# Attention unrolled with causal widths; scan stages with a lagging state sum, more state buffers in the image's place, and x projection and dt in two halves

## The diff under test

In a scan stage the image, which lies in SBUF as `xT`, is given up: its place holds the states H, now with 4 pairs of buffers, and G has 6 pairs. For layer 1 the image is written to DRAM first; after either scan stage it comes back in eight pieces. The sum over the states on TensorE lags by one or two steps by a table. The addition of an iteration's sum moves from after step 2 to the middle of step 3. The x projection, its turn and dt run as two halves of 256 columns on different columns and rows of TensorE, and the preparation of the next chunk is spread over other steps. Keeping the last states moves from VectorE to ScalarE in layer 0. In layer 1 GpSimd makes 6 of the 16 diagonals, where it was 5. The attention has no loops and its own widths for each tanh; its row bias is read in place, its mask covers 128 columns, and the tanh buffers are cleared once at the start of the stage.

```diff
-NA, NHS, NGS, NCS = 6, 3, 3, 4
+NA, NHS, NGS, NCS = 6, 4, 6, 4
+LAG = (1, 1, 1, 2, 2, 1, 1, 1, 1, 1, 2, 1, 2, 1, 2, 1)
...
-        H = whole("H").rearrange("p (n t) -> p n t", t=T)
-        G = whole("G").rearrange("p (n t) -> p n t", t=T)
+        H = xT[:, :].rearrange("p (n t) -> p n t", t=T)
+        G = arena[:, starts["H"]:starts["H"] + 2 * NGS * T].rearrange("p (n t) -> p n t", t=T)
...
-            return n % 2 == 1 if p == 0 else ly == 1 and n in (0, 7, 9, 11, 13)
+            return n % 2 == 1 if p == 0 else ly == 1 and n in (0, 1, 9, 13, 14, 15)
...
# x projection (dt in the same way)
-                    src, dst = order(ly, kx, cx, h), ps[0:XR, M0, :]
-                    m = e.matmul(dst, w["wx"][:, st.kw, h, :], src, start=(h == 0), stop=(h == 1))
+                    src = order(ly, kx, cx, h)
+                    for r in range(2):
+                        dst = ps[CR * r:CR * r + XR, M0, 0:T // 2]
...
+                            half = src[:, T // 2 * r:T // 2 * r + T // 2]
+                        m = e.matmul(dst, w["wx"][:, st.kw, h, :], half, start=(h == 0), stop=(h == 1))
...
# TensorE's order in a scan stage
-                        if n >= 2:
-                            s.ysum(ly, st, n - 2)
-                        elif st.it:
-                            s.ysum(ly, its[st.it - 1], n + NS - 2)
+                        to = st.it * NS + n - 1 - LAG[n]
+                        while summed < to:
+                            s.ysum(ly, its[summed // NS], summed % NS)
+                            summed += 1
...
# ScalarE, layer 0 (and VectorE no more)
+                if st.last:
+                    return
+                e.wait_ge(scan_done, 2 * i + 2)
+                x = 2 * (i % NHS)
+                e.activation(carry[:, st.k, 2 * n:2 * n + 2], H[:, x:x + 2, T - 1], ACT.Copy).then_inc(carried, 1)
...
# VectorE's order
+                        if st.it and n == 3:
+                            s.keep_y(ly, its[st.it - 1])
                         s.scan(ly, st, n, 1)
-                        if st.it and n == 2:
-                            s.keep_y(ly, its[st.it - 1])
...
# SyncE
+                    if ly == 1:
+                        e.dma_start(source, xT[:]).then_inc(x_kept, 16)
+                        e.wait_ge(x_kept, b * 16 + 16)
...
                     Sync(e).run(ly)
                     barrier(e, b * (NSTG + 2) + (2 + 3 * ly))
+                    for c in range(NCH):
+                        e.dma_start(xT[:, c * T:c * T + T], source[:, c * T:c * T + T]).then_inc(x_back[c], 16)
...
# attention
+            def width(s, u, c):
+
+                return min(s.N, s.row0 + I8 * (4 * c + u) + I8 - s.off)
...
+        for blk in range(L // P):
+            seen = P * (blk + 1)
+            half = seen if seen <= PASS else T * -(-seen // (2 * T))
+            for off in range(0, seen, half):
+                N = min(half, seen - off)
...
-                            e.activation(tanh[(4 * u + c) % NT][:, 0:N], a_g[:, off:off + N], ACT.Tanh,
-                                         bias=row_bias[:, 4 * c + u:4 * c + u + 1]).then_inc(th_done, 1)
+                        n, f = a.width(u, c), A16 * a.blk + 4 * c + u
+                        e.activation(tanh[(4 * u + c) % NT][:, 0:n], a_g[:, a.off:a.off + n], ACT.Tanh,
+                                     bias=f_bias[:, f:f + 1]).then_inc(th_done, 1)
...
-                        d = scores[:, N - T:N]
-                        e.tensor_tensor(d, d, before[:, ds(3 * P - r * P, T)], ALU.mult).then_inc(m_done, 1)
+                    d = scores[:, a.N - P:a.N]
+                    e.affine_select(out=d, in_=d, compare_op=ALU.is_gt, fill=0.0, base=0,
+                                    pattern=[[-1, P]], channel_multiplier=1).then_inc(m_done, 1)
```

More of the change, by code:

```diff
@@ L166, in program @@
         s_store = sem("result_stored", False)
+        x_kept = sem("image_kept_in_dram", False)
+        x_back = [sem(f"image_back{c}", False) for c in range(NCH)]
         scan_sems = []
@@ L202, in program, with attn_sem @@
         tk_ps, tk_rdy = sem("tokens_in_psum"), sem("tokens_ready")
[L203 to L206, removed]
+        attn_sems = []
+        def attn_sem(name):
+            s = sem(name, False)
+            attn_sems.append(s)
+            return s
+        cleared = attn_sem("tanh_buffers_cleared")
+        th_done, sc_mm = attn_sem("tanh_done"), attn_sem("tanh_group_read")
+        e_done, m_done = attn_sem("scores_exp"), attn_sem("scores_masked")
+        t_ps, t_sb, o_mm = attn_sem("scores_turned"), attn_sem("turned_copied"), attn_sem("turned_read")
+        den_s, att_s, at_ps, at_add = (attn_sem("denominator"), attn_sem("attended_scaled"), attn_sem("attended_turned"),
+                                       attn_sem("attended_added"))
         lg_ps, lg_rdy = sem("logits_in_psum"), sem("logits_ready")
@@ L331, in dt @@
                 e, w = s.e, lay[ly]
+                e.wait_ge(cr_done, st.p + 1)
                 for h in range(2):
[L333 to L336, removed]
+                    for r in range(2):
+                        m = e.matmul(ps[:, M0 + r, T // 2 * h:T // 2 * h + T // 2], w["wdt"][CR * r + 32:CR * r + XR, st.kw, h * P:h * P + P],
+                                     cr[CR * r + 32:CR * r + XR, :], start=True, stop=True)
+                m.then_inc(dt_done, 1)
             def turn_du(s, st, prepped):
@@ L369, in inputs, with skipped @@
                 m.then_inc(b_ready, 1)
-            def skipped(s, ly, st):
+            def skipped(s, st):
                 e, k, c = s.e, st.k, st.c
-                if ly == 1 and k < 2:
+                if k < 2:
                     for h in range(2):
@@ L452, in diagonal, with abs_relu @@
                 i.then_inc(d_act, 1)
-            def abs_relu(s, ly, st):
+            def abs_relu(s, ly, st, h):
                 e, p = s.e, st.p
[L456 to L464, removed]
+                bias = lay[ly]["dtb"][:, st.kw, h:h + 1]
+                e.wait_ge(dt_done, p + 1)
+                if h == 0 and p:
+                    e.wait_ge(delta_done, p)
+                if h == 0 and p >= 2:
+                    e.wait_ge(rep_done, 64 * (p - 1))
+                raw = ps[:, M0:M0 + 2, T // 2 * h:T // 2 * h + T // 2]
+                e.activation(tmp[:, h, :].rearrange("p (r t) -> p r t", r=2), raw, ACT.Abs, bias=bias)
+                e.activation(delta[:, p % 2, h, :].rearrange("p (r t) -> p r t", r=2), raw, ACT.Relu, bias=bias).then_inc(ar_done, 1)
             def exp(s, st):
@@ L506, in run @@
                 s.copy_rows(its[0])
+                s.abs_relu(ly, its[0], 0)
+                s.abs_relu(ly, its[0], 1)
                 s.copy_b(its[0])
[L508 removed]
                 s.exp(its[0])
@@ L533, in run @@
                             s.decays(ly, nx, n + 2 - NS)
-                        if nx and n == 9:
+                        if ly == 0 and n:
+                            s.keep_state(st, n - 1)
+                        elif ly == 0 and st.it:
+                            s.keep_state(its[st.it - 1], NS - 1)
+                        if late and n == 0:
+                            s.abs_relu(ly, late, 1)
+                        if late and n == 1:
+                            s.exp(late)
+                        if late and n == 2:
+                            s.copy_b(late)
+                            s.log(late)
+                        if late and n == 3:
+                            s.square(late, st.it + 1)
+                        if nx and n == 11:
                             s.copy_du(nx)
-                        if prep and n == 11:
+                        if prep and n == 13:
                             s.copy_rows(prep)
[L538 to L543, removed]
                         if prep and n == 15:
-                            s.log(prep)
-                            s.square(prep, st.it + 2)
+                            s.abs_relu(ly, prep, 0)
                         made = built(ly, its, st, n)
@@ L693, in run @@
                     prep = coming(its, st, 1)
-                    if prep:
-                        s.small(prep)
                     for n in range(NS):
                         s.weigh(st, n)
-                        if nx and n == 3:
+                        if prep and n == 3:
+                            s.small(prep)
+                        if nx and n == 6:
                             s.inputs(ly, nx)
@@ L740, in run @@
                 s.spread(ly, its[0])
-                if its[1].opens:
-                    s.send_c(ly, its[1])
                 for st in its:
+                    nx = coming(its, st, 1)
                     for q in range(NQ):
                         s.load_c(st, q)
[L746 to L749, removed]
+                        if nx and q == 0:
+                            s.send_c(ly, nx)
+                        if nx and q == 6:
+                            s.spread(ly, nx)
         def of(q, n, per):
```

(117 more changed lines are left out.)

193 lines of the change are left out of this document (68 added, 125 removed).

## The program it belongs to

```python
# layers 0 and 1, in each of four directions (row order, column order, and both reversed)
x_dbl = x_flat @ w_xproj                       # 8 + 16 + 16 columns: dt ranks, B, C
delta = softplus(dts @ w_dt + delta_bias)
def step(h, inp):                              # h: 256 channels x 16 states
    h = h * exp(d_i[..., None] * A) + (d_i * u_i)[..., None] * b_i[:, None, :]
    y = einsum('gdn,gn->gd', h, c_i)
# layer 2, position i over positions j < i
score[i, j] = w2 . tanh(W1[:D]^T x_i + W1[D:]^T x_j + b1) + b2
x_i = x_i + sum_j exp(score[i, j]) x_j / (sum_j exp(score[i, j]) + 1e-10)
```

## Baseline

| | value |
|---|---|
| time, median of 3 | 20120.46 us |
| the profiled execution, its time | 20132.21 us |
| its span in the trace | 20130.4 us |
| TensorE matmul busy | 16154.8 us (80%) |
| VectorE busy | 12469.6 us (62%) |
| ScalarE busy | 14277.2 us (71%) |
| GpSimd busy | 11187.4 us (56%) |

### Profiler output for the unedited kernel

How to read it: one execution, slowest core, us unless ns; L and a number is a source line. 1 busy time by engine, 2 the same in 40 slices (tenths; PEclk the granted TensorE clock), 3 DMA queues, 4 the chain that set the end, 5 groups by cost and what they waited for, 6 DMA issues and landing times. The chain is left out here.

```text
span 20130.4 us, 708368 instructions
## 1 busy us (share of the span) xinstructions
PE 16154.8 (80%) x314884; PEld 8223.1 (41%) x314884; DVE 12469.6 (62%) x15168; ACT 14277.2 (71%) x22263; POOL 11187.4 (56%) x5731
## 2 busy tenths in 40 slices
PE   8888888667888888766888888766788888866666
PEld 4554443223554444223454444322455444422232
DVE  8997886104997888201898788510599788810132
ACT  5666776996665777898666677799666577789732
POOL 6995895002995889000898689400499589800000
PEclk9999999888999999888999999888899999988877
DMA  1111221000111222000111122100111122200023
GB/s 52 58 57 42 62 69 39 0 0 27 60 58 40 63 66 67 2 0 9 54 59 48 54 62 67 29 0 0 38 58 58 39 65 67 57 0 0 22 88 113
DMA packets 491538, 881.29 MB, mean 44 GB/s; under 512 B 106272, under 2 KB 107944, under 8 KB 485040
## 3 DMA queue, kind: packets, MB, share of 16 engines
q1 hardware_dynamic: 488624, 837.99, 13.8%
HBM read 639.47 MB, written 30.41 MB: 33 GB/s over the span
## 5 line engine op out<-in xcount | busy, mean ns | idle before, releaser
L680 POOL TENSOR_TENSOR arena<-arena 128x1024 f32<-128x1024 f32 x4096 | 9578.2, 2370 | 816.9 <-DVE arena L578 364.6
L578 DVE TENSOR_TENSOR_SCAN arena<-arena,ps 128x512 f32<-128x512 f32 x7168 | 8730.4, 1265 | 1067.8 <-issue 431.6
L501 ACT ACTIVATE arena<-arena,na 128x512 f32<-128x512 f32 x8192 | 5673.8, 719 | 2356.2 <-DVE arena L578 2304.0
L367 PEld LDWEIGHTS ps<-arena 64*64 64x64 f32 x262144 | 4509.4, 142 | 4075.1 <-DVE arena L578 2121.3
L391 PE MATMUL ps<-arena,pair 128*64 128x512 f32 x16384 | 4916.5, 664 | 1054.8 <-DVE ypad L607 632.5
L367 PE MATMUL ps<-arena 64*64 64x64 f32 x262144 | 5081.3, 229 | 363.7 <-DVE arena L578 285.4
L1201 ACT ACTIVATE arena<-V,row_bias 128x2048 f32<-128x2048 f32 (+3 forms) x3072 | 4535.6, 1564 | 135.1 <-PE ps L1136 124.6
L1136 PE MATMUL ps<-arena,w2pick 128*32 128x512 f32 x18432 | 2578.0, 702 | 1501.9 <-ACT arena L1210 937.7
L1256 POOL TENSOR_TENSOR arena<-arena,before 128x512 f32<-128x512 f32 x128 | 148.3, 1159 | 5436.2 <-ACT arena L1210 5436.2
L1235 DVE COPY arena<-ps 128x512 f32<-128x512 f32 x576 | 384.3, 688 | 4075.9 <-PE ps L1153 4075.4
L1136 PEld LDWEIGHTS ps<-arena,w2pick 128*32 128x32 f32 x18432 | 602.6, 124 | 3213.6 <-issue 2145.3
(11 more groups left out here) (210 smaller groups left out, 10751.1 us busy)
## 6 DMA issues: line engine op xcount, KB each, us to landing
arena<-c_rows_dram SPq DMA_DIRECT2D x4096, 128.0 KB
arena<-arena SPq DMA_DIRECT2D x640, 256.0 KB
arena<-in_u_dram SPq DMA_DIRECT2D x64, 1024.0 KB, 7.4
xT<-residual_dram SPq DMA_DIRECT2D x12, 2048.0 KB, 7.8
residual_dram<-xT SPq DMA_DIRECT2D x8, 2048.0 KB, 6.3
xT<-in_xT_dram SPq DMA_DIRECT2D x4, 2048.0 KB, 8.2
out_dram<-xT SPq DMA_DIRECT2D x4, 2048.0 KB, 6.3
c_rows_dram<-arena SPq DMA_DIRECT2D x320, 16.0 KB, 1.5
```

Of the source, the lines that this page charges most:

```text
L367: m = e.matmul(b[HP * x:HP * x + HP, u, at:at + HP], duT[HP * r:HP * r + HP, it % 2, j, g * HP:g * HP + HP], D[HP * r:HP * r + HP, 2 * q + ...
L501: e.activation(decay[:, j % NA, :], turned(d) if st.turn_b else d, ACT.Exp, scale=w["na"][:, st.kw, g, q:q + 1]).then_inc(a_ready, 1)
L578: e.tensor_tensor_scan(H[:, 2 * (i % NHS) + h, :], decay[:, j % NA, :], b_pair(i)[:, h, :], first, ALU.mult, ALU.add).then_inc(scan_done, 1)
L680: e.tensor_tensor(G[:, 2 * (i % NGS):2 * (i % NGS) + 2, :], H[:, 2 * (i % NHS):2 * (i % NHS) + 2, :], c.to_broadcast([P, 2, T]), ALU.mult) ...
```

## On the chip

Run time went down by 7.4%.

The kernel after takes 18632.88 us (median of 3 runs, 18613.17 to 18635.63), the kernel before 20120.46 us. The ratio is 0.9259, with a 95% interval of 0.9238 to 0.9280: 7.4% faster, some 1490 us, where 860 us were predicted. The span of the profiled execution fell from 20130.4 to 18633.9 us, by 1496.5 us.

What follows compares the result with a forecast made beforehand. The prediction took attention as bound by ScalarE's tanh and the scan stages as paced by GpSimd, VectorE close behind. Gains of 450 + 260 + 220 - 70 = 860 us gave 19260 us, between 19060 and 19520 in 8 of 10 cases.

Steps and rivals of the forecast that it cites:

- Layer 1's scan stage, forecast 260 us: Layer 1's scan iterations: buffers and lag remove most GpSimd idle time, less 0.6 us for the sixth diagonal; 2 us for 128 iterations.
- an iteration takes 48.2 us: Layer 1's scan stage: one iteration's length before the change, with GpSimd idle for about 3 us of it.
- Attention by fewer tanh columns, forecast 430 us of tanh: Attention: causal widths cut 1.18 to 1.05 million columns per partition at 0.83 ns each, giving back 107 us an image.
- What else attention gains: Attention: shorter exps and dropped row bias copies add 10 us, clearing buffers costs a few; about 450 us with tanh, four images.
- bound by ScalarE: Attention: ScalarE is the limit, busy for 845.5 of 900 us, nearly all of it tanh.
- Layer 0's scan stage, forecast 220 us: Layer 0's scan iterations: GpSimd busy for 556 of 600 us, some 43 us an iteration; 1.7 of 3 idle us come back.
- The mechanism: Scan stages: the sum waits for the addition, filling three G buffers; six G, four H and the lag remove most waiting.
- The halves of x projection and dt unload TensorE, which isn't what ends the waits.: Scan stages: splitting these matmuls lightens TensorE but does not end GpSimd's waits; no gain was counted for it.
- Costs, forecast 70 us: Around the scan stages: unhidden image store, eight reloads with a first-piece wait, longer drains; 15 to 20 us an image.
- The way to end slower: Scan stages: new order makes TensorE or ScalarE wait each iteration, 256 iterations 4 us longer, about 20760 us; slower: chance 0.04.

## Review

### Why the prediction missed: the right direction, 630 us too little

The change made the kernel faster, as forecast, but the forecast gain was 860 us and the measured one about 1490, so that 18632.88 us lies below the stated range of 19060 to 19520. Main cause of the measured outcome: the change takes away nearly all the idle time of the engine that limits each large stage. In the scan stages 851 us were gained: GpSimd, which sets their pace, stood idle for 82 us of layer 0's stage and 163 us of layer 1's, and now for 6 and 10. With three pairs of buffers alone put back, 1161 us were lost. In attention, 617 us were gained: ScalarE has 436 us less tanh to do, and idles 132 us less. The miss is made up of four terms: 285 us in layer 1, 167 in attention, 86 in layer 0 and 99 in the costs.

- **Layer 1's scan stage, forecast 260 us.** This was the largest wrong term: 545 us. Its step that failed is "an iteration takes 48.2 us", with GpSimd idle for about 3 us of it, of which 2 would come back net. That one iteration lay in the cheapest of four directions: they took 49.4, 54.5, 48.1 and 50.3 us. GpSimd's own work, 45.0 us by the spacing of its instructions, was what the forecast had implied (48.2 less some 3); its idle time was 5.1 us an iteration on average, not 3, and all but 0.3 us of it went. Less 0.6 us for the sixth diagonal that is over 4 us an iteration, twice the forecast.
- **Attention by fewer tanh columns, forecast 430 us of tanh.** Right: the busy time of the tanh fell from 4535.6 to 4099.9 us, by 436 us. The estimate came from 0.83 ns a column and the columns that the causal widths leave.
- **What else attention gains, forecast 10 us an image for exps and row bias copies less a few for clearing buffers, in all some 450 us with the tanh.** The 10 us were right: the exps took 5.0 us less an image and the copies of the row bias 6.7, some 47 us in all. Missing was ScalarE's idle time in the tanh stretch, which fell from 58.2 to 25.1 us an image, 132 us in all: the step that failed is that "bound by ScalarE", busy for 845.5 of 900 us, left the other 54 us at their full length. In the kernel before, 46.4 of the first image's 59.3 idle us lay in the blocks whose second pass was narrow. With only the cutting of the passes put back to a full one and a rest, the kernel took 18776.22 us, 143 us more, with the same tanh time.
- **Layer 0's scan stage, forecast 220 us.** 306 us. The forecast took 1.7 us of 3 idle us an iteration back. GpSimd had 2.6 idle us and lost 2.4 of them. VectorE is nearly at its floor too here, busy for 590.12 of 600 us after the change. In the kernel before it was busy for 40.8 us an iteration (39.8 after), where the whole iteration now takes 40.7, so the move of its state copies to ScalarE may have been needed for the last of the gain; no run puts it back alone.
- **The mechanism: TensorE's state sum waits for the addition into the image, and six G buffers, four H buffers and the lag take most of that away.** Right, and the parts need each other. The wait was real: 79.1 us in 1200 us of the first scan stage, in 27 waits of up to 3.6 us. With the lag and the place of the addition alone put back, and all the buffers kept, it was there again (72.1 us), 451 us were lost, and layer 0 took 1372.0 us an image, as before the change. With the lag kept and three pairs of buffers, layer 0 took 1472.5 us, 99 us more than before the change. With the lag, the addition and the steps of the preparation all as before, the new buffers, halves and state copies still brought 372 of the 851 us; the new orders brought 478. So under the old order the buffers, with what came beside them, bring less than half of it.
- **"The halves of x projection and dt unload TensorE, which isn't what ends the waits."** Wrong, but of small size: with those matmuls issued twice, so that they hold TensorE for as long as before the change, the kernel took 18774.78 us, 142 us more. A step's inputs and its sum take TensorE 2.10 of GpSimd's 2.33 us by the distance of their starts, and in layer 1 the preparation of a chunk comes on top: TensorE is busy for 884.84 of 1000 us. What the halves gave under the old order wasn't measured by itself.
- **Costs, forecast 70 us.** There was no net cost: outside the three stages 29 us were gained. The store of the image for layer 1 is issued while the stage of projection and convolution runs (at 1526 us of the first image, 6.2 us to landing), so something does hide it. The eight pieces that come back are waited for a little at most: the first matmuls after a scan stage stood idle behind VectorE for 6.7 us in the first image before and 13.5 after, over two stages. Against this, the second chunk is no longer prepared in full before a stage's first step, which is worth 12 us an image (with the preparation at its old steps the stretch between the two scan stages was 216.6 us, else 204.9).
- **The way to end slower, a new wait for TensorE or ScalarE in every iteration.** No such wait came in the kernel after. Nearest to it is the lag with three pairs of buffers, where GpSimd waited for the state sum for 818 us: layer 0 was slower than before the change, the whole kernel, at 19793.87 us, still faster.

What stays open: the 372 us of buffers, halves, state copies and the choice of diagonals under the old order aren't told apart, nor are the 4 pairs of H from the 6 pairs of G. Why the preparation at its old steps helps layer 0 and harms layer 1 when the lag is undone isn't shown either.

### What to carry to other kernels

Where one engine feeds two others in a fixed order, keep it from waiting in front of work that the others need: put the instruction that would wait one or two steps later, and give the data that it holds more buffers. Half of this may gain little or lose: in layer 0 here the lag without the buffers cost 99 us an image, and the buffers (with the halves and the state copies) without the lag gained nothing or about half of the 76 us, by where the preparation stood. Take the idle time of a stage from all its iterations, not from one, and count an engine's floor by the spacing of its instructions; nearly all the idle time above that floor could be had here. In a pipeline of passes, cut the work into passes of equal size: here a short pass left the other engine no time to finish the long one before it.

### What the runs showed of the hardware

A wait of TensorE costs more than its own length. Its timeline in the first scan stage of the kernel before:

```profile
400.79 0.60 PE L391 MATMUL ps<-arena,pair 128*64 128x512 f32 x2
401.62 1.16 PE L367 MATMUL ps<-arena 64*64 64x64 f32 x64 [0.24 <-DVE arena L578]
406.34 1.98 PE L391 MATMUL ps<-arena,pair 128*64 128x512 f32 x4 [3.55 <-DVE ypad L607]
408.24 1.99 PE L367 MATMUL ps<-arena 64*64 64x64 f32 x64
410.16 1.80 PE L391 MATMUL ps<-arena,pair 128*64 128x512 f32 x4
411.88 1.16 PE L367 MATMUL ps<-arena 64*64 64x64 f32 x64
412.98 1.08 PE L391 MATMUL ps<-arena,pair 128*64 128x512 f32 x4
```

After 3.55 us of idle time the same matmuls took 1.98 and 1.99 us in place of 1.08 and 1.16. The granted clock was 1.00 from 402.8 to 404.8 us, within the gap, 0.50 from 404.9 to 411.6, the lower of the two levels, and 1.00 again from 411.7. From start to start a step took 3.82 us in that time (406.34 to 410.16) in place of 2.10, while GpSimd needs 2.33. The two steps from 406.34 to 412.98 took 6.64 us where 4.2 would do, so this wait cost its own 3.55 us and 2.4 more. The same stretch in the kernel after has no gap:

```profile
405.37 1.08 PE L403 MATMUL ps<-arena,pair 128*64 128x512 f32 x4
406.38 1.16 PE L381 MATMUL ps<-arena 64*64 64x64 f32 x64
407.47 1.08 PE L403 MATMUL ps<-arena,pair 128*64 128x512 f32 x4
408.48 1.16 PE L381 MATMUL ps<-arena 64*64 64x64 f32 x64
409.57 1.09 PE L358 MATMUL ps<-ident,arena 128*128 128x128 f32 x8
```

The mean granted clock in layer 1's scan stage rose from 0.93 (1900 to 2900 us before) to 0.97 (the same window after); with the levels at 1.2 and 2.4 GHz that is 14% of the time at the lower level and then 6%.

```profile
1900.00:2900.00 1000.00, 886.19 (x21886) 476.46 (x21884) 840.14 (x967) 748.12 (x1682) 888.39 (x487) 0.93 0.23 65
```

GpSimd's recorded durations grew while its pace did not change. The mean weighing was recorded with 2370 ns before and 2472 after, yet back to back they start 2.32 us apart before and 2.33 after; the records overlap. What makes them longer isn't settled: with the preparation at its old steps the weighings stood idle for as little (100.9 us in place of 99.7), and their mean record was 2396 ns. The Trainium skill, "Perfetto Trace Analysis", section "GPSIMD Engine Instruction", advises to time such instructions by the spacing of their starts and not by the reported duration. The two traces agree with that: read by durations, GpSimd would seem to have become 4% slower.
